# A delta-rule recurrence on full 128x128 operands with zero blocks instead of 64x64 blocks

## The edit

MTb, BB and the state SB get 128 columns for each pair of heads where they had 64. The two heads' 64x64 blocks lie on the diagonal of a 128x128 block, and the rest is zero: GpSimd clears MTb, BB and SB ahead of the loop. The `rec` step is two matmuls (K=128, M=128, N=128) where it was four (64, 64, 64), and the output step two (128, 32, 128) where it was four (64, 32, 64). VectorE writes MTb, and ScalarE BB, in two instructions of 64 partitions each. The state's update takes 256 columns where it took 128. The output lies in one PSUM bank where it took two, and QE's product has a bank of its own where it shared one with the scores. A semaphore increment ahead of each `rec` on TensorE is gone.

```diff
--- before.py
+++ after.py
@@ -1738,15 +1738,14 @@
         UBD = [sb(f"UBD{b}", [P, HB, CT, DK]) for b in range(2)]
         atm = [sb(f"atm{b}", [P, HB, P]) for b in range(2)]
         QE = [sb(f"QE{b}", [P, 2, P]) for b in range(2)]
-        MTb = [sb(f"MTb{b}", [P, 2, CT, DK]) for b in range(2)]
-        BB = [sb(f"BB{b}", [P, 2, CT, DK]) for b in range(2)]
+        MTb = [sb(f"MTb{b}", [P, 2, CT, P]) for b in range(2)]
+        BB = [sb(f"BB{b}", [P, 2, CT, P]) for b in range(2)]
         gI = [sb(f"gI{b}", [P, 2, CT, DK]) for b in range(2)]
-        SB = sb("SB", [P, CT, 2, DK])
+        SB = sb("SB", [P, CT, 2, P])
         GM = sb("GM", [P, T, 2, CT, 2]); gall = sb("gall", [P, T * CT * 2])
         causal = sb("causal", [P, P]); id64 = sb("id64", [P, DK]); chunk = sb("chunk", [P, CT])
-        atp = ps("atp", [P, 2, 512]); uwp = ps("uwp", [P, 512]); mtp = ps("mtp", [P, 512])
-        bp = ps("bp", [P, 512]); op = ps("op", [P, 2, 512]); rp = ps("rp", [P, 512])
-        qep = atp[:, 0, 2 * P:]
+        atp = ps("atp", [P, 2, 512]); uwp = ps("uwp", [P, 512]); qep = ps("qep", [P, 512])
+        mtp = ps("mtp", [P, 512]); bp = ps("bp", [P, 512]); op = ps("op", [P, 512]); rp = ps("rp", [P, 512])
         wl, gm_done, gm_mm, gm_cp = sem("w5_loaded"), sem("gm_done"), sem("gm_mm"), sem("gm_copied")
         cleared = sem("delta_cleared")
         al, unit, prod, row = sem("a_loaded"), sem("unit_set"), sem("products"), sem("rows_done")
@@ -1755,7 +1754,7 @@
         t_loaded = [sem(f"tt_loaded{b}") for b in range(2)]
         df, dt_, af, at_, mf, mt_, gi = (sem(n) for n in ("dve_front", "dve_tail", "act_front", "act_tail",
                                                           "pe_front", "pe_tail", "gI_done"))
-        held, sheld, aheld, theld = (sem(f"p5_{n}_held") for n in ("pool", "sp", "act", "pe"))
+        held, sheld, aheld = sem("p5_pool_held"), sem("p5_sp_held"), sem("p5_act_held")
         block = st.enter_context(nc.Block())
 
         @block.sync
@@ -1813,7 +1812,7 @@
             pool.wait_ge(unit, 1)
             nc.gpsimd.memset(TT[:].rearrange("p t c i -> p t (c i)")[:, :, 0:C * C:C + 1], 1.0).then_inc(unit, 1)
             for b in range(2):
-                for buf in (KBD, TTb, UBD):
+                for buf in (KBD, TTb, UBD, MTb, BB):
                     nc.gpsimd.memset(buf[b][:], 0.0)
             nc.gpsimd.memset(SB[:], 0.0).then_inc(cleared, 1)
             pool.wait_ge(gm_cp, 1)
@@ -1849,13 +1848,17 @@
             def front_b(t, b):
                 act.wait_ge(mf, MF(t, "b"))
                 act.wait_ge(dt_, DT(t - 2, "S_3"))
-                nc.scalar.activation(BB[b][:].rearrange("p a c x -> p (a c x)"), bp[:], ACT.Copy).then_inc(af, 1)
+                for q in range(2):
+                    r = slice(DK * q, DK * q + DK)
+                    last = nc.scalar.activation(BB[b][r, :, :, r],
+                                                bp[r, :].rearrange("p (a c x) -> p a c x", a=2, c=CT), ACT.Copy)
+                last.then_inc(af, 1)
 
             def tail(t, b):
                 act.wait_ge(mt_, MT_(t, "o"))
                 act.sem_inc(aheld, 1)
-                nc.scalar.activation(o_all[:, bass.ds(t, 1), :].rearrange("p o (a q x) -> p (o q) a x", a=2, q=2),
-                                     op[:, :, 0:P].rearrange("p q (a x) -> p q a x", a=2), ACT.Copy).then_inc(at_, 1)
+                nc.scalar.activation(o_all[:, bass.ds(t, 1), :].rearrange("p o c -> p (o c)"), op[:, 0:E],
+                                     ACT.Copy).then_inc(at_, 1)
 
             def both(t, b):
                 front_uw(t, b)
@@ -1915,15 +1918,19 @@
                 dve.wait_ge(mf, MF(t, "mt"))
                 dve.wait_ge(mt_, MT_(t - 2, "rec_3"))
                 dve.wait_ge(gi, t + 1)
-                nc.vector.tensor_tensor(MTb[b][:], gI[b][:], mtp[:].rearrange("p (a c x) -> p a c x", a=2, c=CT),
-                                        ALU.subtract).then_inc(df, 1)
+                for q in range(2):
+                    r = slice(DK * q, DK * q + DK)
+                    last = nc.vector.tensor_tensor(MTb[b][r, :, :, r], gI[b][r, :, :, :],
+                                                   mtp[r, :].rearrange("p (a c x) -> p a c x", a=2, c=CT),
+                                                   ALU.subtract)
+                last.then_inc(df, 1)
 
             def t_s(t, b, c):
                 dve.wait_ge(mt_, MT_(t, f"rec_{c}"))
                 if c == 0:
                     dve.wait_ge(af, AF_(t, "B"))
                 nc.vector.tensor_tensor(SB[:, (c + 1) % CT, :, :], BB[b][:, :, c, :],
-                                        rp[:, 0:P].rearrange("p (a c) -> p a c", a=2), ALU.add).then_inc(dt_, 1)
+                                        rp[:, 0:2 * P].rearrange("p (a c) -> p a c", a=2), ALU.add).then_inc(dt_, 1)
 
             def both(t, b):
                 f_at(t, b)
@@ -1958,7 +1965,7 @@
             def f_at(t, b, turn):
 
                 pe.wait_ge(loaded[b], 16 * LA * (turn + 1))
-                pe.wait_ge(df, DF(t - 1, "QE"))
+                pe.wait_ge(df, DF(t - 1, "atm"))
                 for h in range(HB):
                     r = slice(DK * (h % 2), DK * (h % 2) + DK)
                     last = nc.tensor.matmul(atp[:, h % 2, (h // 2) * P:(h // 2) * P + P], QK[b][r, h // 2, 0, :],
@@ -2003,8 +2010,8 @@
             def t_ob(t, b):
                 pe.wait_ge(at_, AT(t - 1, "O"))
                 for h in range(HB):
-                    last = nc.tensor.matmul(op[:, h % 2, (h // 2) * DK:(h // 2) * DK + DK], atm[b][:, h, :],
-                                            UW[b][:, h, 0:DK], start=(h < 2), stop=False, skip_group_check=True)
+                    last = nc.tensor.matmul(op[:, h * DK:(h + 1) * DK], atm[b][:, h, :], UW[b][:, h, 0:DK],
+                                            start=(h == 0), stop=False, skip_group_check=True)
                 last.then_inc(mt_, 1)
 
             def t_rec(t, b, c):
@@ -2012,19 +2019,13 @@
                 pe.wait_ge(dt_, DT(t, f"S_{c - 1}") if c else DT(t - 1, "S_3"))
                 if c == 0:
                     pe.wait_ge(df, DF(t, "MT"))
-                pe.sem_inc(theld, 1)
                 for a in range(2):
-                    for q in range(2):
-                        r = slice(DK * q, DK * q + DK)
-                        last = nc.tensor.matmul(rp[r, a * DK:(a + 1) * DK], MTb[b][r, a, c, :], SB[r, c, a, :],
-                                                start=True, stop=True)
+                    last = nc.tensor.matmul(rp[:, a * P:(a + 1) * P], MTb[b][:, a, c, :], SB[:, c, a, :],
+                                            start=True, stop=True)
                 last.then_inc(mt_, 1)
                 for a in range(2):
-                    for q in range(2):
-                        r = slice(DK * q, DK * q + DK)
-                        last = nc.tensor.matmul(op[C * c:C * c + C, q, a * DK:(a + 1) * DK],
-                                                QE[b][r, a, C * c:C * c + C], SB[r, c, a, :],
-                                                start=False, stop=True, skip_group_check=True)
+                    last = nc.tensor.matmul(op[C * c:C * c + C, a * P:(a + 1) * P], QE[b][:, a, C * c:C * c + C],
+                                            SB[:, c, a, :], start=False, stop=True, skip_group_check=True)
                 if c == CT - 1:
                     last.then_inc(mt_, 1)
```

## What the kernel has to compute

```python
# the delta rule of layer 1, after q, k, v have been projected, convolved and rotated
def step(S, xs):                       # one chunk of 32 tokens, one head, S is 64 x 64
    qi, ki, ui, wi, g = xs
    attn = qi @ jnp.swapaxes(ki, -1, -2) * tril_inc
    u_t = ui - wi @ S
    o_i = qi @ S + attn @ u_t
    S_new = g[..., None, None] * S + jnp.einsum('bhck,bhcv->bhkv', ki, u_t)
    return (S_new, o_i)
S, o = jax.lax.scan(step, S0, (mv(q), mv(k), mv(u), mv(w), mv(gm)))   # T @ v = u, T @ kb = w
o = rmsnorm(o, o_norm_w)
core = o.reshape(b, l, H * dv) @ Wo
return core + gate * frac
```

## The kernel as it stood

| | before |
|---|---|
| time, median of 3 | 3297.53 us (3295.97 to 3300.8) |
| profiled execution: time, span | 3297.53 us, 3295.7 us |
| PE busy, whole span | 2748.0 us (83%) |
| DVE busy, whole span | 2269.1 us (69%) |
| ACT busy, whole span | 1569.4 us (48%) |
| first to last `rec` matmul of the delta rule | 2866.8 to 3129.5 us |
| granted TensorE clock from 2870 to 3130 us | 1.00 of full speed |

### Its profile

The page is one execution under the profiler, slowest core; times in us unless marked ns, Lnnn a source line. Parts: engine busy times, 40 slices in busy tenths (PEclk is TensorE's granted clock), DMA queues, the critical chain, the costliest instruction groups (busy, mean ns, idle before and its releaser), DMA issues. The chain is left out here.

```text
span 3295.7 us, 91261 instructions
## 1 busy us (share of the span) xinstructions
PE 2748.0 (83%) x35152; PEld 1709.1 (52%) x35152; DVE 2269.1 (69%) x4259; ACT 1569.4 (48%) x2125; POOL 372.2 (11%) x317
## 2 busy tenths in 40 slices
PE   4887999899989998999999759999877770399954
PEld 3331466666645765666665225555455550277733
DVE  1547888888878887888999225555578885633367
ACT  0330566676667776667777731111165661133310
POOL 0227000000000000000000200000022221011134
PEclk7995799999989999999999879999887885699966
DMA  3226011101111011111010010000012222133301
GB/s 101 76 81 105 3 25 26 22 7 25 25 25 25 10 19 25 25 25 24 14 17 6 5 48 26 26 13 13 2 39 73 74 73 81 48 103 103 83 20 38
DMA packets 129635, 130.19 MB, mean 40 GB/s; under 512 B 75810, under 2 KB 107172, under 8 KB 123940
## 3 DMA queue, kind: packets, MB, share of 16 engines
q1 hardware_dynamic: 123556, 120.92, 15.4%
q10 hardware_dynamic: 4224, 4.19, 0.4%
q0 software_dynamic: 1536, 0.40, 0.1%
HBM read 78.41 MB, written 46.66 MB: 38 GB/s over the span
## 5 line engine op out<-in xcount | busy, mean ns | idle before, releaser
L646 DVE TENSOR_REDUCE attn_pm<-attn_MS 128x1 f32<-128x512 f32 (+3 forms) x2304 | 1336.1, 640 | 229.5 <-PE attn_MS L690 202.7
L630 ACT ACTIVATE attn_PT<-attn_ES 128x1024 f32<-128x1024 f32 (+5 forms) x1152 | 1038.9, 951 | 405.6 <-PE attn_ES L725 403.0
L690 PE MATMUL attn_MS<-attn_KX,attn_QX 96*32 96x512 bf16 (+10 forms) x9216 | 1055.1, 377 | 7.9 <-DVE attn_pm L646 5.6
L725 PE MATMUL attn_ES<-attn_QX,attn_KX 99*32 99x512 bf16 (+7 forms) x9216 | 785.0, 363 | 73.1 <-issue 33.1
L740 PE MATMUL attn_OP<-attn_PT,attn_VH 128*17 128x512 f32 (+2 forms) x4608 | 663.2, 568 | 10.3 <-issue 10.2
L690 PEld LDWEIGHTS attn_MS<-attn_KX,attn_QX 96*32 96x32 bf16 x9216 | 413.8, 97 | 294.0 <-issue 117.1
L725 PEld LDWEIGHTS attn_ES<-attn_QX,attn_KX 99*32 99x32 bf16 x9216 | 380.4, 97 | 221.4 <-issue 64.9
L740 PEld LDWEIGHTS attn_OP<-attn_PT,attn_VH 128*17 128x17 f32 x4608 | 192.8, 99 | 64.6 <-issue 16.9
L1100 PE MATMUL l0out_ring<-l0out_w,l0out_sT 128*128 128x512 f32 x512 | 224.9, 592 | 0.0
L685 PE MATMUL attn_MS<-attn_maskb,identb 128*32 128x128 bf16 (+3 forms) x2048 | 172.9, 207 | 38.2 <-DMA attn_QX<-qk_parts 25.5
L578 POOL TENSOR_SCALAR attn_parts<-attn_nmT 32x128 bf16<-32x128 f32 x16 | 22.6, 1413 | 1430.2 <-DVE attn_nmT L655 1430.2
(11 more groups left out here) (271 smaller groups left out, 3074.0 us busy)
## 6 DMA issues: line engine op xcount, KB each, us to landing
attn_KX<-qk_parts SPq DMA_DIRECT2D x96, 128.0 KB, 6.4
attn_QX<-qk_parts SPq DMA_DIRECT2D x96, 128.0 KB, 7.1
vk_beta<-front_vk SPq DMA_DIRECT2D x8, 1024.0 KB, 3.9
kq_transposed<-front_qkG SPq DMA_DIRECT2D x8, 1024.0 KB, 4.3
delta_VK<-vk_beta SPq DMA_DIRECT2D x32, 256.0 KB, 2.7
delta_QK<-kq_transposed SPq DMA_DIRECT2D x32, 256.0 KB, 2.8
attn_out<-attn_OS SPq DMA_DIRECT2D x128, 34.0 KB
x_res<-in_L_attn_x_dram ACTq DMA_DIRECT2D x8, 512.0 KB, 9.4
```

The lines of the kernel that those rows point to most:

```text
L630: nc.scalar.activation(PT[u % NPT][:, 512 - wa:512 + wb], ES[half][:, 512 - wa:512 + wb], ACT.Exp, scale=DH ** -0.5).then_inc(exp_done, 1)
L646: nc.vector.tensor_reduce(pm[r][:, i, c:c + 1], MS[slot][:, 0:w], AX.X, ALU.max).then_inc(max_taken, 1)
L690: last = nc.tensor.matmul(MS[slot][r, 0:seen], QX[b][0:ROWS, i * P + 32 * g:i * P + 32 * g + 32], KX[b][0:ROWS, 512 * c:512 * c + seen], s ...
L725: last = nc.tensor.matmul(ES[half][r, o + past:o + w], KX[b][0:MAXR, kt * P + 32 * g:kt * P + 32 * g + 32], QX[b][0:MAXR, a + past:a + w], ...
```

## Forecast, written ahead of the run

TensorE was taken to bound the loop: 0.10 us more a chunk, one of four hidden, about 0.30 us a tile, 9.6 us in 32, plus 1.2 us in the last tile, about 11 us: 3308 us, range 3300 to 3317.

## Timing with the edit

The edit cost 1.3% of the run time.

| | before | after |
|---|---|---|
| time, median | 3299.16 us (3295.97 to 3305.38, 4 runs) | 3339.88 us (3329.61 to 3348.15, 4 runs) |
| ratio to before | 1 | 1.0127, 95% interval 1.0107 to 1.0146 |
| profiled execution: time, span | 3297.53 us, 3295.7 us | 3347.92 us, 3346.1 us |
| first to last `rec` matmul | 2866.8 to 3129.5 us: 262.7 us | 2873.1 to 3181.3 us: 308.2 us |
| granted TensorE clock in the loop's full stretches (2870 to 3130, 2880 to 3140 us) | 1.00 | 1.00 |

The kernel became 40.7 us slower (35 to 48 us by the interval). In the two profiled executions the loop of the delta rule accounts for 45.5 us.

What follows compares the result with a forecast made beforehand.

Steps and rivals of the forecast that it cites:

- TensorE is the bound: In the delta rule's loop TensorE sets the time: busy 64.59 of 65 us, VectorE 21.2 and ScalarE 23.2.
- The recurrence step goes from 0.38 to 0.54 us in each chunk: In each chunk `rec` becomes four records of `uw`'s shape at 135 ns each: 0.54 us, where it took 0.38.
- The output products go from 0.35 to 0.29 us in each chunk: In each chunk four output records with 128 moving columns, priced at `qe`'s 73 ns each: 0.29 us, from 0.35.
- The second chunk is free, as a wait hides its 0.10 us: Ahead of `qe` the weight load idled 0.22 us for ScalarE's UW, hiding one of four chunks' 0.10 us.
- VectorE, ScalarE and GpSimd cost nothing but in the last tile, which takes 1.2 us more: Wider work hides in idle time or behind the solve; only the last tile's longer chain shows, 1.2 us.
- The way to the other side: `rec` goes at `qe`'s 73 ns; a chunk takes 0.15 us less, kernel about 3279 us; chance of faster 0.08.

## Looking back

### Why the prediction was wrong

The forecast was 3308 us, 11 us slower, range 3300 to 3317; the kernel took 3339.88 us, 41 us slower. The direction and the bounding engine were right; the price of the output products was wrong, even in its sign.

**The main cause.** TensorE bounds the delta rule's loop, and the full-width products with zero blocks give up that small matmuls in different parts of the array run at the same time. With both the recurrence step and the output products put back on 64x64 and 64x32 blocks, and the wider buffers and the work of the other engines left as changed, the loop took 263.1 us, against 262.7 before and 308.2 changed, and the kernel's time was 0.9984 (0.997 to 0.9998) of the one before. With the output products alone put back it was 1.0048 (a tile of 128 tokens 0.79 us shorter than changed), with the recurrence step alone put back 1.0047 (0.72 us shorter). The two parts weigh about the same.

**TensorE is the bound: right.** It was busy 64.59 of 65 us before and 65.00 of 65 after.

**The recurrence step goes from 0.38 to 0.54 us in each chunk: near in its net size, in part by luck.** It was priced at half of a group with twice its records and exactly its new shape (128*128 weights, 128 moving columns). Measured are 0.54 us behind the group of that same shape, 0.59 behind the other group with 128*128 weights and 0.64 behind two with 128*64 weights. So the four steps of a tile grew by 0.90 us, where the forecast had 4 x 0.16 = 0.64. But the two groups with 128*128 weights that stand ahead of a step got 0.09 us shorter each, which the forecast did not have, and net 0.72 us is left. The 135 ns a record of the forecast was a mean as well: the single records begin 112 ns apart, and the rest is the first weight load and the change to the next group.

**The output products go from 0.35 to 0.29 us in each chunk: this is the step that failed.** They went from 0.34 to 0.55 us: forecast 0.24 us less in a tile, measured 4 x 0.21 = 0.84 us more, before what a wait hid of it (below). The price of 73 ns a record was read off a group of eight records in 0.58 us that also had 128 moving columns, but 64 output columns placed in turn in the two halves of the output partitions. A mean distance of 73 ns hid that two records start 7 ns apart and the next two 109 ns later. The full output products read all 128 partitions and write the same 32, so no two of their records lie in different parts of the array, and they came one at a time: 3 x 109 ns and a first load of 24 ns make 352 ns from the first record to the last, and 203 ns more pass until the next group. On blocks they wrote the same 32 partitions too, but two heads read different halves of the input partitions, and the eight records went in pairs every 56 ns, 198 ns in all, with 146 ns to the next group. That step alone is 1.08 us of the 1.14 us by which a tile was missed (forecast 0.30, measured 1.44).

That the halves run side by side was measured apart, in the kernel before: with two of the four matmuls of QE's group issued twice, so that its twelve records were split 8 to 4 between the halves, that group took 1.017 us, and split 6 to 6 it took 0.806 us. The difference, 0.211 us, is two records of 106 ns, and the smaller half cost nothing. The Trainium skill, "TensorEngine Tiling (Array Packing)", section "Key Properties", says that different tiles of the array can load weights and multiply in parallel; this trace agrees, with two records of QE's group every 109 ns and one record of the full output products every 109 ns.

**The second chunk is free, as a wait hides its 0.10 us: right in what the wait hides, wrong in that it covers the growth.** Before the change TensorE waited there for ScalarE's copy of UW, and the output products took 0.457 us up to the next group; they went to 0.554, where the others went from 0.344 to 0.554. So the wait hid 0.11 us, once in a tile; the group had grown by twice that.

**VectorE, ScalarE and GpSimd cost nothing but in the last tile, which takes 1.2 us more: right.** The state's update went from 284 ns to the 420 forecast, each tile's MTb and BB took two instructions, and with only TensorE's part put back the loop was 0.4 us longer than before. Those 0.4 us are in the last tile, where nothing stands between one recurrence step's state and the next step that needs it. From one step to the next it took 0.92 us there before, 1.05 with only TensorE's part put back and 1.22 in the changed kernel; over the tile's three distances and its last step that makes 1.1 us.

**The way to the other side**, a kernel at about 3279 us, assumed the recurrence step at 73 ns a record. On full operands no second part of the array is free, and its records began 112 ns apart at the closest.

### What to carry to other kernels

A mean distance between records is a price only for groups that use the array in the same way. Before a small matmul is priced by a bigger neighbour, look at single starts: records that begin a few ns apart share the array, and a merged or zero-padded form loses that. Count the records on the fullest row and column part, not the matmuls, and add what lies between groups when the shape of the weights changes.

### What the runs showed of the hardware

The groups of TensorE are named as in the kernel: `at`, `uw`, `qe`, `mt` and `b` in the front, `ob` (the masked scores times U), `rec` and `op` (the output products) in the tail.

- **Order hardly matters within four matmuls.** With `qe`'s heads in the order 0, 2, 1, 3 the pairs were still there, 13 ns apart and not 7, and the group took 594 ns against 588.
- **A change of the weights' shape costs about 0.09 us, and then the first load shows.** From the last record of `ob` (128*128 weights) to `rec` it was 205 ns when `rec` had 64*64 weights and 112 ns when it had 128*128 too, and 112 ns is also the distance between the records of `ob`. With a change of shape, the next group began 148, 203 or 309 ns after the last record of groups whose records or pairs come every 59 (`rec` on blocks), 109 (`qe`, full `op`) or 216 ns (`mt`, `b`). The semaphore increment that the change took away is not the reason: from `qe` and `mt` to `rec` it was 203 and 309 ns with it and 202 and 309 without. Behind `qe` and `mt` the four full `rec` records took 437 ns from first to last, behind `ob` 388 and behind `uw` 335 ns: the first full weight load, 0.10 us, was hidden behind `uw` and half hidden behind `ob`, where the shape stays, and not hidden where it changes. The Trainium skill, "TensorEngine Tiling (Array Packing)", section "Key Properties", says that changing the tiling mode, and not just the tile, drains TensorE; this agrees with the 205 against 112 ns.
- **128 columns of weights hold a record as long as 128 moving columns.** `ob` moves only 64 columns with 128*128 weights, and its records came every 112 ns, like those of `uw` and the full `rec`, which move 128. The full `op`, 32 columns of weights and 128 moving, had one every 109 ns.
- **The code outside the change drifts.** Attention, the same in both kernels, ended 7.5 us apart in the two profiled executions, and kernels without a change to it scattered over up to 27 us between executions, so the loop's span says more of a change of some us than the time does.
